# A decoder layer on one core: the addition of epsilon to the norm variances moves from VectorE to GpSimd

## The diff under test

The addition leaves the step `var` of VectorE, with its two waits, and stands at the head of the step `rstd` of GpSimd. The lists of the steps are the same.

```diff
@@ -469,6 +469,10 @@
                 t = norm[n]
 
                 def go(b, _):
+                    pool.wait_ge(mv_done[n], b.count(2, 2))
+                    if b.since(1):
+                        pool.wait_ge(rstd_done[n], b.count(1))
+                    nc.gpsimd.tensor_scalar(t["vareps"][:, :], t["mv"][b.par][:, :, 1], 1e-5, None, ALU.add).then_inc(vareps_done[n], 1)
                     pool.wait_ge(vareps_done[n], b.count(1, 1))
                     if b.since(2):
                         pool.wait_ge(xn_done[n], b.count(2, -2))
@@ -741,10 +745,6 @@
                         dve.wait_ge(xn_done[n], b.count(2, -2))
                     for i in range(T):
                         nc.vector.bn_aggr(t["mv"][b.par][:, i, :], t["stats"][:, i, :]).then_inc(mv_done[n], 1)
-                    dve.wait_ge(mv_done[n], b.count(2, 2))
-                    if b.since(1):
-                        dve.wait_ge(rstd_done[n], b.count(1))
-                    nc.vector.tensor_scalar(t["vareps"][:, :], t["mv"][b.par][:, :, 1], 1e-5, None, ALU.add).then_inc(vareps_done[n], 1)
                 return go
```

## The program it belongs to

```python
def _layernorm(x, axis=-1, eps=1e-05):
    m = jnp.mean(x, axis=axis, keepdims=True)
    v = jnp.var(x, axis=axis, keepdims=True)
    return (x - m) / jnp.sqrt(v + eps)
...
    x = x + _L0_attn_ref(_layernorm(x, axis=-1), L0_attn_Wqkv, L0_attn_Wproj, L0_attn_bproj)
    x = x + _L0_xattn_ref(_layernorm(x, axis=-1), ctx_1024, L0_xattn_Wq, L0_xattn_Wk, L0_xattn_Wv, L0_xattn_Wo)
    x = x + _L0_ffn_ref(_layernorm(x, axis=-1), L0_ffn_Wr, L0_ffn_router_bias, L0_ffn_Wg, L0_ffn_Wu, L0_ffn_Wd, L0_ffn_conv_w, L0_ffn_conv_b)
```

## The kernel as it stood

| what | value |
| --- | --- |
| median of three executions | 180.59 us |
| span of the profiled execution | 179.1 us |
| profiled execution, TensorE busy | 159.0 us (89%) |
| VectorE busy | 141.6 us (79%), 464 instructions |
| ScalarE busy | 126.9 us (71%) |
| GpSimd busy | 87.9 us (49%), 171 instructions |
| chain that ended last: TensorE, ScalarE, GpSimd, VectorE | 62%, 10%, 4%, 4% |
| idle of VectorE's `norm` that ended with a `rstd` | 1.1 us, 2 waits |

### One profiled run, no edit

One profiled execution on the slowest core, in us unless ns is written; L12 is line 12 of the kernel. 1 busy time (PEld: TensorE's weight loads), 2 busy tenths in 40 slices (PEclk: granted clock), 3 DMA queues, 4 the chain that ended last, 5 costly groups with the idle time before them and its releaser, 6 DMA issues.

```text
span 179.1 us, 7215 instructions
## 1 busy us (share of the span) xinstructions
PE 159.0 (89%) x2682; PEld 117.8 (66%) x2682; DVE 141.6 (79%) x464; ACT 126.9 (71%) x283; POOL 87.9 (49%) x171
## 2 busy tenths in 40 slices
PE   6999497887888989999999999999799999998663
PEld 6978365564566766776788667877377668675343
DVE  2335979999976999999899899889878765868831
ACT  7266379673974768977866888847947879974670
POOL 4534667325103411356364275142744475698893
PEclk9999879999999999999999999999999999999999
DMA  5557113220332321320330133122310001010102
GB/s 133 175 207 224 40 48 96 73 60 18 93 76 49 80 66 37 91 63 9 81 91 18 38 76 78 35 62 51 77 37 29 7 6 31 2 33 0 33 0 59
DMA packets 19594, 11.11 MB, mean 62 GB/s; under 512 B 3188, under 2 KB 19188, under 8 KB 19560
## 3 DMA queue, kind: packets, MB, share of 16 engines
q1 hardware_dynamic: 19368, 10.26, 21.7%
q0 software_dynamic: 192, 0.39, 0.8%
HBM read 3.10 MB, written 1.05 MB: 23 GB/s over the span
## 4 chain that ended last, share of the span: by engine, by line
PE 62%; ACT 10%; issue 9%; DMA 6%; POOL 4%; DVE 4%; SPq 3%; ACTq 0%; POOLq 0%; DVEq 0%
PE self_bank L939 13%; PE pv_bank L939 12%; PE max_pair L939 8%; PE cross_bank L939 7%; PE soft_pair L939 7%; PE ffn_bank L939 7%; DMA bproj_all<-bproj_dram 4%; ACT probs L641 3%; PE self_bank L943 2%; SPq L363 2%; PE pv_bank L1115 2%; DMA qs<-qparts 1%; ACT hidT L711 1%; ACT vs L634 1%; DVE negmax L832 1%
## 5 line engine op out<-in xcount | busy, mean ns | idle before, releaser
L832 DVE TENSOR_REDUCE negmax<-max_pair 128x4 f32<-128x1024 f32 (+3 forms) x56 | 49.9, 915 | 6.8 <-PE max_pair L939 6.7
L641 ACT ACTIVATE probs<-soft_pair 128x1024 f32<-128x1024 f32 x40 | 41.1, 1027 | 9.8 <-PE soft_pair L939 9.3
L475 POOL TENSOR_TENSOR rstd<-vareps,exponent 128x2 f32<-128x2 f32 x24 | 17.2, 719 | 29.0 <-DVE vareps L747 28.7
L939 PE MATMUL pv_bank<-probs,vs 128*32 128x128 f32 (+3 forms) x512 | 19.0, 301 | 0.2 <-DVE x L864 0.2
L516 POOL TENSOR_TENSOR shared<-shared,tapped 128x256 f32<-128x256 f32 x24 | 17.6, 733 | 2.2 <-ACT tapped L675 1.5
L939 PEld LDWEIGHTS pv_bank<-probs,vs 128*32 128x32 f32 x512 | 13.4, 110 | 5.7 <-issue 1.8
L939 PE MATMUL max_pair<-ks,qs 64*64 64x128 bf16 (+3 forms) x512 | 15.9, 230 | 0.0
L939 PE MATMUL soft_pair<-qs,ks 64*64 64x128 bf16 (+3 forms) x512 | 15.8, 230 | 0.0
L939 PE MATMUL max_pair<-later_key,eye 64*64 64x128 bf16 (+1 forms) x224 | 11.2, 237 | 4.6 <-DMA qs<-qparts 1.4
L939 PEld LDWEIGHTS max_pair<-later_key,eye 64*64 64x64 bf16 x224 | 5.3, 105 | 11.4 <-issue 5.0
L524 POOL TENSOR_TENSOR hid<-hraw,cw 128x256 f32<-128x256 f32 x16 | 9.8, 613 | 5.4 <-DVE hraw L917 4.0
(11 more groups left out here) (182 smaller groups left out, 409.8 us busy)
## 6 DMA issues: line engine op xcount, KB each, us to landing
ks<-kparts SPq DMA_DIRECT2D x45, 64.0 KB, 2.0
qs<-qparts SPq DMA_DIRECT2D x45, 64.0 KB, 2.1
out_dram<-result SPq DMA_DIRECT2D x8, 128.0 KB, 1.9
ctxin<-ctxT_dram SPq DMA_DIRECT2D x1, 896.0 KB, 10.8
xin<-x_dram SPq DMA_DIRECT2D x1, 768.0 KB, 12.8
W<-weights_dram SPq DMA_DIRECT2D x1, 710.5 KB, 6.0
qs<-maxparts SPq DMA_DIRECT2D x32, 4.0 KB
xin<-x_dram SPq DMA_DIRECT2D x2, 128.0 KB, 2.5
```

The costliest lines, as they stand in the source:

```text
L475: nc.gpsimd.tensor_tensor(t["rstd"][b.par][:, :], t["vareps"][:, :], exponent[:, :], ALU.pow).then_inc(rstd_done[n], 1)
L641: nc.scalar.activation(probs[b.par][u][:, :, :], soft_pair[:, :].rearrange("p (r x) -> p r x", r=2), ACT.Exp).then_inc(exp_done, 1)
L832: nc.vector.tensor_reduce(negmax[:, :, first:first + n, t], of_unit(max_pair, 64 * t + 64, n, at), AX.X, ALU.max, negate=True).then_inc(ma ...
L939: return nc.tensor.matmul(out, lhsT, rhs, start=start, stop=stop, skip_group_check=True)
```

## Measured

Run time went up by 1.3%.

Four executions of the changed kernel took 181.32 to 183.25 us, median 181.97 us. The kernel before, four times, took 178.65 to 180.62 us, median 180.05 us. The ratio is 1.0126 with a 95% interval of 1.0066 to 1.0185: slower by 1.2 to 3.3 us, inside the 2% measure and clear of the noise.

A forecast was written before the change was run, and what follows sets the result against it. The prediction took TensorE to bound most of the kernel (89% busy, 62% of the chain). Losses of 0.8 us on GpSimd less 0.3 us on VectorE made half a microsecond: 181.0 us forecast, range 179.0 to 182.6 us.

The forecast's parts named there:

- One addition takes GpSimd 0.3 us: GpSimd, each of 24 norms: addition 0.20 to 0.24 us plus 0.1 us wait for the sum, 7.2 us in all.
- Where GpSimd waits for the variance, the power comes 0.1 us later: From aggregation's end to power: about 0.2 us plus one handover before, about 0.3 us plus one handover after.
- Near the start, near 20 us, two powers stand in a row behind the masks, 0.6 us: Near the start, GpSimd is late and two powers stand on the chain behind the masks: 0.6 us lost.
- Slack hides most of the others; 0.2 us: Norms after the start: VectorE waited only 1.1 us for powers, so slack hides most; 0.2 us allowed.
- its slower case: GpSimd's longer queue delays first batches' mask and key steps, last batches' convolution steps: 184.4 us; 9% for over 2% slower.
- VectorE gets time back, worth 0.3 us of the end: VectorE, 24 additions removed: about 0.11 us a norm, 2.6 us over the kernel; 0.3 us credited in the sum.

## Afterwards

### Why the kernel became slower, and which steps of the prediction held

The kernel became slower through GpSimd's 24 new additions, each ahead of the power that makes a norm's factor out of the variance, and of them through five. With the addition on GpSimd in only five of the 24 norms the kernel took 181.87 us against 180.33 us, a ratio of 1.0113 (1.0058 to 1.0167), about as much as the whole change (1.0126); with the addition on GpSimd in the other 19 alone, the ratio was 0.9986 (0.9946 to 1.0026). With the addition of GpSimd put in and VectorE's kept, the ratio was 1.0141 (1.0095 to 1.0187): no relief of VectorE is needed for the loss.

- *One addition takes GpSimd 0.3 us: 0.20 to 0.24 us and about 0.1 us until the power may use the sum.* It held: 0.23 us and 0.08 us. The Trainium skill (GPSIMD Engine Reference, Instruction dispatch) says that consecutive GpSimd instructions are no barrier between the engine's cores, so that one which reads what another core wrote in the instruction ahead needs a wait on that one's semaphore. Each power here has such a wait on the addition ahead of it, and the 0.08 us passed there in the trace.
- *Where GpSimd waits for the variance, the power comes 0.1 us later.* It held: 0.39 us after the aggregation's end instead of 0.28 us.
- *Near the start, near 20 us, two powers stand in a row behind the masks, 0.6 us.* It held: 0.65 us, with TensorE's waits for the two normalised tiles growing from 1.47 and 0.23 us to 1.80 and 0.55 us.
- *Slack hides most of the others; 0.2 us.* This step failed. The later losses are 0.30 us near 94 us, 0.19 us near 151 us and 0.22 us at the last norm, 0.71 us together. The prediction looked only at who waits for a power (VectorE, 1.1 us in all) and not at who waits for the steps behind the power in GpSimd's list. The loss of 0.30 us is of that kind: the power itself had a microsecond to spare, but the sum of the shared and skipped parts of batch 0 (`base`) stood behind it, and VectorE and then TensorE waited for that. The loss of 0.19 us comes from a step behind a power as well, but nobody waited for it: a later `base` ran beside a small VectorE product, which took 0.68 us instead of 0.17 us. At the last norm VectorE waited 0.29 us for the power itself. The prediction did name a longer queue of GpSimd as its slower case, but priced it at 0.3 us for half of all norms (184.4 us; 180.59 us and 12 times 0.3 us make 184.2 us); here it was two places. It also took VectorE's 1.1 us of waits for later ones, but both lie at the first two norms, at 4.89 and 6.74 us; later powers that VectorE used at once, without a wait, passed for ones with slack.
- *VectorE gets time back, worth 0.3 us of the end.* About 0.10 us was seen, in one place. VectorE's busy time fell by 4.3 us, but the profile after shows its wait for powers at 3.9 us instead of 1.1 us: it arrived earlier and waited. Near 161 us it paid: VectorE handed GpSimd its weights (`cw`) at 156.29 instead of 156.40 us although the steps around it ran 0.15 us later than before, GpSimd's steps came sooner against the rest, and a VectorE step that ran beside them (`biased`) took 0.26 us instead of 0.36 us. With the addition left out of both engines the ratio was 1.0003 (0.9953 to 1.0053), an interval that does not rule out 0.3 us.
- *The first norm* was not in the sum; it cost 0.12 us.

The forecast sum was 0.5 us. The losses read from the two traces make 1.38 us, and the medians differ by 1.92 us (181.97 less 180.05). The terms that were off are the later norms (0.2, in truth 0.7 us), the gain on VectorE (0.3, in truth 0.1 us) and the first norm (left out, in truth 0.1 us). The time lay within the range of 179.0 to 182.6 us, above the 181.0 us forecast, and the change by less than 2% came as forecast; but the sum held a quarter of the measured change, so it is the width of the range and not the sum that took it in. What lies between 1.38 and 1.92 us is within the interval of the ratio (1.2 to 3.3 us); a part of it may be the clock, told below, and that stays open.

### What to carry to other kernels

Before you give a small step to an engine that works down a fixed list, don't ask only who waits for the step's result: ask who waits for each later entry of that list, until the engine next sits idle. An engine that is 49% busy has room on average, and what counts are the few stretches in which it is behind; here five of 24 places made a loss as large as all 24 together, and the other 19 none that shows. An engine whose order has been fitted to an arrival time may gain nothing from an earlier one, as at the last norm here, so a relief is best shown by taking the work away altogether.

### What the runs showed that was not expected

VectorE's small operations stretched while GpSimd ran a large one: the product of 128x16 took 0.17 us before and 0.68 us after, in the latter case ending 0.03 us after GpSimd's operation; a VectorE step near 11 us took 0.83 us beside GpSimd's addition of the bias and 0.43 us without it. In all eight traces the stretch near 147 to 148 us goes with the addition of norm 3 of batch 5. In the four with this addition on GpSimd the product took 0.67 to 0.69 us, and another of the same size (`wsel`), about 1 us ahead of it, 0.17 us. In the four without it the first took 0.17 to 0.18 us and `wsel` 0.64 to 0.65 us, beside a GpSimd operation of 128x256. Beside a power of 128x2 `wsel` did not stretch. The normalisation step, which reads one tensor of 128x128 and two columns, stretched too: it took 0.74 us at 164.70 us beside a GpSimd operation of 128x256, against a median of 0.34 us. The Trainium skill (GPSIMD Engine Reference, Key points) says that GpSimd shares its SBUF interfaces with VectorE and contends with VectorE instructions that have two SBUF inputs; the two products and the step near 11 us have two, and for them the traces agree.

TensorE's clock differs between executions of one kernel. In the profiled execution of the kernel before (busy us of TensorE first, granted clock in the third column from the end):

```profile
18.00:21.30 3.30, 1.16 (x6) 0.74 (x6) 3.00 (x17) 1.02 (x2) 2.64 (x8) 1.00 0.20 49
21.30:24.70 3.40, 3.17 (x12) 2.54 (x12) 2.76 (x13) 1.80 (x6) 1.56 (x3) 0.50 0.03 7
24.70:28.00 3.30, 2.43 (x13) 1.73 (x12) 2.74 (x11) 3.30 (x9) 2.20 (x4) 1.00 0.41 103
```

After a stretch in which TensorE was busy for 1.16 of 3.30 us, its clock was granted at half (1.2 GHz) for 3.4 us and then in full (2.4 GHz) again. Of the 48 executions of the kernel before that ran beside the experiments, the 13 with a mean granted clock of at least 0.995 averaged 178.9 us, the 16 near 0.99 averaged 180.0 us, and the 19 at about 0.98 or lower averaged 181.4 us: more than the whole change. The stretch ahead of the drop is the one that the change lengthens near 20 us. The drop doesn't always follow: in the profiled execution of the kernel with only the five additions on GpSimd TensorE was busy for 1.01 us of the same 3.30 us, and the clock stayed at 2.4 GHz. Of the 30 executions of kernels with the two additions there on GpSimd, 2 had a clock of at least 0.995; of the 80 without them, 19. That hints that the later powers also bring the low clock more often, but these counts are too small to show it. The loss is not the clock's alone: of the executions at about 0.98 or lower, those with only the five additions on GpSimd averaged 182.1 us (5 executions), those with only the other 19 there 180.6 us (5), and those of the kernel before beside them 181.3 us (6).
